# Two pairs of normalised rows, another order of the first projections, and query copies on ACT in a fused attention and expert kernel

**Trace summary.** The page is one execution under the profiler, slowest core; times in us unless marked ns, Lnnn a source line. Parts: engine busy times, 40 slices in busy tenths (PEclk is TensorE's granted clock), DMA queues, the critical chain, the costliest instruction groups (busy, mean ns, idle before and its releaser), DMA issues.

```text
span 152.2 us, 2663 instructions
## 1 busy us (share of the span) xinstructions
PE 143.4 (94%) x846; PEld 107.8 (71%) x846; DVE 113.9 (75%) x327; ACT 94.2 (62%) x189; POOL 88.5 (58%) x124
## 2 busy tenths in 40 slices
PE   7698899999999999999899999989999999999991
PEld 2246576557786678887678987767878888888880
DVE  3779899768564269669978972625996999999973
ACT  3267769358689976179334367659895865775600
POOL 8779999999987999799477452350000033033030
PEclk9999999999999999999999999999999999999998
DMA  4997748992001776000000000000002690000002
GB/s 163 335 277 197 164 94 277 328 298 76 4 2 22 267 249 227 0 0 0 2 4 0 0 0 4 0 0 0 0 6 72 184 277 26 0 0 0 4 0 69
DMA packets 8093, 13.81 MB, mean 91 GB/s; under 512 B 1224, under 2 KB 2248, under 8 KB 8016
## 3 DMA queue, kind: packets, MB, share of 16 engines
q1 hardware_dynamic: 7392, 13.06, 28.1%
q0 software_dynamic: 288, 0.30, 0.9%
q10 hardware_dynamic: 400, 0.30, 0.7%
HBM read 11.86 MB, written 0.28 MB: 80 GB/s over the span
## 4 chain that ended last, share of the span: by engine, by line
PE 70%; DVE 15%; issue 5%; DMA 4%; ACT 2%; POOL 1%; POOLq 1%; DVEq 0%; SPq 0%
PE ps L1301 65%; DMA q_st<-h_lo 2%; DVE x L1075 2%; DMA x_sb<-in_x 2%; DVE w_hi L1212 1%; DVE ps L928 1%; PE ps L1367 1%; POOL root L452 1%; DVE part L1248 1%; ACT big L836 1%; POOLq L120 1%; DVE h_lo L977 1%; DVE x L1257 1%; DVE h_lo L1212 1%; DVE xn L896 1%
## 5 line engine op out<-in xcount | busy, mean ns | idle before, releaser
L486 POOL TENSOR_TENSOR o_sb<-o_sb,part 128x512 f32<-128x512 f32 x5 | 6.9, 1382 | 38.1 <-DVE part L1248 32.5
L928 DVE CUSTOM_DVE_ANT_0 ps<-ps,mask 128x512 f32<-128x512 f32 x32 | 22.1, 702 | 5.0 <-PE ps L1301 4.8
L836 ACT ACTIVATE big<-ps,early_sb 128x512 f32<-128x512 f32 x32 | 20.7, 682 | 8.1 <-PE ps L1301 8.1
L616 ACT ACTIVATE big<-ps 128x1024 f32<-128x1024 f32 x16 | 16.4, 1027 | 6.3 <-PE ps L1301 6.0
L1301 PE MATMUL ps<-q_st,k_st 128*128 128x256 f32 x64 | 18.3, 374 | 0.0
L1301 PE MATMUL ps<-k_st,q_st 96*128 96x512 f32 x32 | 14.2, 454 | 1.5 <-DVE mx L928 1.1
L1301 PE MATMUL ps<-maskT,identb 128*128 128x512 bf16 (+3 forms) x42 | 15.0, 357 | 0.0
L1301 PE MATMUL ps<-w_hi,h_hi 128*128 128x512 f32 (+1 forms) x36 | 14.1, 392 | 0.0
L1301 PE MATMUL ps<-w_lo,h_hi 128*128 128x512 f32 (+1 forms) x36 | 13.2, 368 | 0.0
L1212 DVE TENSOR_TENSOR h_lo<-big,h_hi 128x512 fp32r<-128x512 f32 x16 | 12.5, 811 | 0.9 <-ACT h_hi L844 0.6
L1301 PEld LDWEIGHTS ps<-q_st,k_st 128*128 128x128 f32 x64 | 12.5, 195 | 0.9
(11 more groups left out here) (261 smaller groups left out, 392.1 us busy)
## 6 DMA issues: line engine op xcount, KB each, us to landing
w_raw<-in_chunks SPq DMA_DIRECT2D x12, 256.0 KB, 6.4
w_raw<-w_rows SPq DMA_DIRECT2D x8, 256.0 KB, 4.5
adj_sb<-in_adj SPq DMA_DIRECT2D x4, 256.0 KB, 5.0
k_raw<-in_chunks SPq DMA_DIRECT2D x4, 256.0 KB, 3.4
big<-in_chunks SPq DMA_DIRECT2D x4, 256.0 KB, 3.6
late_sb<-in_late SPq DMA_DIRECT2D x1, 540.5 KB, 5.7
q_raw<-in_chunks SPq DMA_DIRECT2D x2, 256.0 KB, 5.4
early_sb<-in_early SPq DMA_DIRECT2D x1, 387.0 KB, 3.9
```

What stands on the lines that cost most here:

```text
L486: nc.gpsimd.tensor_tensor(acc[:, :], acc[:, :], part[:, e % 2, :], ALU.add).then_inc(S["acc_made"], 1)
L616: nc.scalar.activation(big[:, 2 * h:2 * h + 2, :], ps[:, b:b + 2, :], ACT.Exp, scale=DH ** -0.5)\
L836: nc.scalar.activation(whole[:, c, :], ps[:, (c + 1) % 4, :], ACT.Gelu, bias=e_("fb1", i, E * KT)).then_inc(S["h_act"], 1)
L928: nc.vector.tensor_tensor_reduce(out=ps[:, n % 2, :], in0=ps[:, n % 2, :], in1=mask[:, t, :], scale=1.0, scalar=-3e38, op0=ALU.add, op1=AL ...
```

**Old kernel.**

| what | value |
|---|---|
| device time, median of 3 runs (lowest to highest) | 154.18 us (153.84 to 154.86) |
| profiled execution: its own time, and its span | 153.97 us, 152.2 us |
| busy: PE, DVE, ACT, POOL | 143.4, 113.9, 94.2, 88.5 us |
| PE busy in 3.0 to 10.5, 10.5 to 17.4, 17.4 to 48.0 us | 6.29 of 7.50, 5.80 of 6.90, 30.19 of 30.60 us |
| PE busy in 48 to 76, 76 to 100, 100 to 152.2 us | 27.52 of 28.00, 23.56 of 24.00, 47.99 of 52.20 us |
| chain that ended last, by engine | PE 70%, DVE 15%, issue 5%, DMA 4% |
| DVE, first statistics of four tiles, their means, the base of the power | 0.87, 0.38, 0.17 us |
| ACT, one copy of 32x256 from PSUM | 0.36 us |
| ACT, issue of two query DMAs (12.10 us on) | 1.17 us |

**Task.**

```python
def _L0_gnn_ref(h_target, h_neigh, adjacency, edge_types, Wq, bq, Wk, bk, Wv, bv, Wo, bo, E):
    msg = h_neigh[None, :, :] + E[edge_types]
    q = (h_target @ Wq.T + bq).reshape(Bt, H, DH)            # 512 rows, 8 heads of 16
    k = (msg @ Wk.T + bk).reshape(Bt, Bn, H, DH)
    v = (msg @ Wv.T + bv).reshape(Bt, Bn, H, DH)
    scores = jnp.einsum('bhd,bnhd->bhn', q, k) / np.sqrt(DH).astype(np.float32)
    attn = masked softmax of scores by the adjacency
    out = jnp.einsum('bhn,bnhd->bhd', attn, v).reshape(Bt, d)
    return out @ Wo.T + bo

x = x + _L0_gnn_ref(_layernorm(x, axis=-1), ...)             # the diff acts here ...
x = x + _L0_ffn_ref(_layernorm(x, axis=-1)[None], L0_ffn_W1, L0_ffn_b1, L0_ffn_Wg, L0_ffn_bg, L0_ffn_Wd, L0_ffn_bd)[0]
                                                             # ... and on bd, the biases of the 8 experts, here
x = x + _L1_gnn_ref(_layernorm(x, axis=-1), adj, L1_gnn_Wq, L1_gnn_Wk)
x = x + _L1_ffn_ref(_layernorm(x, axis=-1)[None], L1_ffn_Wg, L1_ffn_bg, L1_ffn_W1, L1_ffn_b1, L1_ffn_W2, L1_ffn_b2)[0]
```

**Patch.** The first layer norm goes in two pairs of tiles, with a power for each, and DVE adds the messages between them. The keys of all heads are projected before the first queries, and the keys of head 1 after them. The first four units are tiles 0 and 1 of head 0, then of head 1. The queries of pair 1 are stacked by ACT copies, half of the columns at a time, and no longer by DMAs. Unit 4 stands ahead of the first transposes of maxima. On POOL the low part of the expert biases comes behind the power of the second layer norm's first pair, and one weight chunk is split behind the next power and not ahead of it.

```diff
--- before.py
+++ after.py
@@ -63,7 +63,7 @@
 
 
 
-POWERS = [("ln1", T), ("ln2a", 2), ("ln2b", 2), ("f0", 1), ("f1", 1), ("f2", 1), ("f3", 1),
+POWERS = [("ln1a", 2), ("ln1b", 2), ("ln2a", 2), ("ln2b", 2), ("f0", 1), ("f1", 1), ("f2", 1), ("f3", 1),
           ("ln4a", 2), ("ln4b", 1), ("ln4c", 1)]
 POWER = {}
 N_POWERS = _place(POWER, POWERS)
@@ -71,7 +71,7 @@
 
 
 
-PROJ = {"k0": 2, "k1": 3, "q0a": 7, "k": 6, "q": 2, "q0b": 4}
+PROJ = {"k0": 2, "k": 6, "q0a": 7, "k1": 3, "q": 2, "q0b": 4}
 PROJ_NO = {name: i for i, name in enumerate(PROJ)}
 TURN_BANKS = [4, 5]
 V_BANKS = [3, 7]
@@ -270,7 +270,7 @@
 
         names = """ld_x ld_base ld_all ld_keys ld_wv ld_late ld_rows ld_ones ones_made ones_first st_out mask_made msg_made identb_made
             sel_made ln1 ln2 ln4 fr pr_mm pr_hi pr_lo v_mm v_made v_biased xT1_tr xT1 mt_tr mt_made sa
-            rowmax negm_made nm_tr nm_in sb_mm exp1 pv1 o_copied o_tr o_normed at_tr at_copied op_mm x1_made
+            rowmax negm_made nm_tr nm_in sb_mm exp1 pv1 q1_made o_copied o_tr o_normed at_tr at_copied op_mm x1_made
             xT2_tr xT2_lo xT2 h0_mm h0_act h0_hi h0_lo lg0_mm lg0_shift lg0_act gate0 gm2 combined
             f_tr f_copied kq_mm q_copied kq_ss kq_max kq_root kq_normed kq_tr
             kq_copied at2_mm exp2 pv2 x3_made xT4_tr xT4_hi xT4_lo y_half h_mm h_act h_hi_s h_hi_a
@@ -302,8 +302,6 @@
 
             k, i = divmod(n, 4)
             hf, p = divmod(k, PAIRS)
-            if k == 0:
-                return hf, p, i // 2, i % 2
             return hf, p, 2 * hf + i % 2, i // 2
 
         def half_cols(i):
@@ -386,7 +384,6 @@
             sp.wait_ge(S["zeroed_k"], 1)
             stack_keys_hi(sp, 2)
             stack_keys_lo(sp, 2)
-            stack_queries_lo(sp, 1)
             stack_keys_hi(sp, 3, (2,))
             stack_keys_lo(sp, 3)
             stack_queries_hi(sp, 2)
@@ -486,7 +483,8 @@
                 nc.gpsimd.tensor_tensor(acc[:, :], acc[:, :], part[:, e % 2, :], ALU.add).then_inc(S["acc_made"], 1)
 
             pool.wait_ge(S["zeroed"], 1)
-            power("ln1")
+            power("ln1a")
+            power("ln1b")
             pool.wait_ge(S["ld_base"], 16)
             nc.gpsimd.tensor_scalar(identb[:, :], ident, 1.0, 0.0, ALU.mult, ALU.add).then_inc(S["identb_made"], 1)
 
@@ -518,26 +516,26 @@
             nc.gpsimd.tensor_tensor(w1_lo, l_("w1"), w1_hi, ALU.subtract).then_inc(S["w1_made"], 1)
             nc.gpsimd.tensor_tensor(xbo[:, :, :], x_sb[:, :, :], r_("bo").unsqueeze(1).to_broadcast([P, T, D]),
                                     ALU.add).then_inc(S["xbo_made"], 1)
-            low = slice(BLOCK, 2 * BLOCK)
-            pool.wait_ge(S["bd_hi"], 1)
             pool.wait_ge(S["xbo_made"], 1)
-            nc.gpsimd.tensor_tensor(bd_st[low, :], bd_sb[low, :], bd_st[low, :], ALU.subtract)\
-                .then_inc(S["bd_made"], 1)
-            pool.wait_ge(S["bd_made"], 1)
             wg = l_("wg0").rearrange("p (k e) -> p k e", k=KT)
             then(nc.gpsimd.tensor_scalar(wg_st[:, :, 0:E], wg, 1.0, 0.0, ALU.mult, ALU.add))
             nc.gpsimd.tensor_tensor(wg_st[:, :, E:2 * E], wg, wg_st[:, :, 0:E], ALU.subtract)\
                 .then_inc(S["wg_made"], 1)
             power("ln2a")
             pool.wait_ge(S["ln2"], 2)
+            low = slice(BLOCK, 2 * BLOCK)
+            pool.wait_ge(S["bd_hi"], 1)
+            nc.gpsimd.tensor_tensor(bd_st[low, :], bd_sb[low, :], bd_st[low, :], ALU.subtract)\
+                .then_inc(S["bd_made"], 1)
+            pool.wait_ge(S["bd_made"], 1)
             then(nc.gpsimd.tensor_scalar(wg1_st[:, 0:E], l_("wg1"), 1.0, 0.0, ALU.mult, ALU.add))
             nc.gpsimd.tensor_tensor(wg1_st[:, E:2 * E], l_("wg1"), wg1_st[:, 0:E], ALU.subtract)\
                 .then_inc(S["wg1_made"], 1)
-            for c in range(WD_CHUNKS, 14):
+            for c in range(WD_CHUNKS, 13):
                 split(c)
             power("ln2b")
             pool.wait_ge(S["ln2"], 4)
-            for c in range(14, 21):
+            for c in range(13, 21):
                 split(c)
             power("f0")
             split(21)
@@ -594,6 +592,18 @@
                 nc.scalar.copy(maskT[:, n, half_cols(hf)], ps[:, MT_BANKS[hf], :].bitcast(BF16)
                                .rearrange("p (n q) -> p n q", n=T)[:, n, :]).then_inc(S["mt_made"], 1)
 
+            def second_queries(hf, blocks):
+
+                src = slice(BLOCK, 2 * BLOCK)
+                for b in blocks:
+                    if b == 2:
+                        act.wait_ge(S["pr_lo"], PROJ_NO["q"] + 1)
+                    else:
+                        act.wait_ge(S["pr_hi"], PROJ_NO["q"] + 1)
+                    part_ = proj_lo if b == 2 else proj_hi
+                    nc.scalar.copy(q_st[b * BLOCK:(b + 1) * BLOCK, 1, half_cols(hf)], part_[src, 1, half_cols(hf)])\
+                        .then_inc(S["q1_made"], 1)
+
             def first_ones(h):
                 b = slice(3 * BLOCK, 4 * BLOCK)
                 nc.scalar.copy(k_st[b, h, :], ident[b, 3 * BLOCK + h:3 * BLOCK + h + 1].to_broadcast([BLOCK, N]))\
@@ -662,22 +672,23 @@
             project_hi("k0", k_st[:, 0, :], e_("bk0", 0, 2))
             act.wait_ge(S["ld_base"], 16)
             turned(0)
-            project_hi("k1", k_st[:, 1, :], e_("bk0", 1, 2))
+            project_hi("k", proj_hi[:, 0, :], e_("bk"))
             project_hi("q0a", q_st[:, 0, half_cols(0)], e_("bq0"), half_cols(0))
             turned(1)
-            project_hi("k", proj_hi[:, 0, :], e_("bk"))
+            project_hi("k1", k_st[:, 1, :], e_("bk0", 1, 2))
             act.wait_ge(S["zeroed_k"], 1)
             stack_keys_hi(act, 3, (0,))
             project_hi("q", proj_hi[:, 1, :], e_("bq"))
+            second_queries(0, (0, 1))
             project_hi("q0b", q_st[:, 0, half_cols(1)], e_("bq0"), half_cols(1))
-            stack_queries_hi(act, 1)
+            second_queries(0, (2,))
             values_copy(0)
-            first_ones(2)
             mask_copy(0)
             max_into_queries(0)
             values_copy(1)
+            first_ones(2)
+            exponentials(0)
             first_ones(3)
-            exponentials(0)
             max_into_queries(1)
             exponentials(1)
             exponentials(2)
@@ -702,6 +713,8 @@
                     act.wait_ge(S["ld_bd"], 16)
                     nc.scalar.copy(bd_st[0:2 * BLOCK, :], bd_sb).then_inc(S["bd_hi"], 1)
                 exponentials(2 * k + 1)
+                if k == 2:
+                    second_queries(1, (0, 1, 2))
             rows_high(0)
 
             act.wait_ge(S["warmed"], 1)
@@ -903,12 +916,14 @@
                 scaled(src, dst, tiles, name, done)
 
             dve.wait_ge(S["ld_x"], 16)
-            statistics(x_sb, range(T))
-            variances(range(T), "ln1")
-
+            statistics(x_sb, [0, 1])
+            variances([0, 1], "ln1a")
             dve.wait_ge(S["ld_keys"], 16)
             nc.vector.tensor_scalar(msgT[:, :], e_("hnT"), e_("e1"), None, ALU.add).then_inc(S["msg_made"], 1)
-            scaled(x_sb, xn, range(T), "ln1", S["ln1"])
+            statistics(x_sb, [2, 3])
+            variances([2, 3], "ln1b")
+            scaled(x_sb, xn, [0, 1], "ln1a", S["ln1"])
+            scaled(x_sb, xn, [2, 3], "ln1b", S["ln1"])
 
             def low_part(name, rows_, dst, high, bias, cols=slice(0, N)):
 
@@ -979,11 +994,14 @@
 
             second, third = slice(BLOCK, 2 * BLOCK), slice(2 * BLOCK, 3 * BLOCK)
             every = slice(0, P)
-            for a in range(2):
+            def first_keys_low(a):
                 low_part(f"k{a}", second, k_st[second, a, :], k_st[second, a, :], e_("bk0", a, 2)[second, :])
+
+            first_keys_low(0)
+            low_part("k", every, proj_lo[:, 0, :], proj_hi[:, 0, :], e_("bk"))
             low_part("q0a", third, q_st[third, 0, half_cols(0)], q_st[third, 0, half_cols(0)], e_("bq0")[third, :],
                      half_cols(0))
-            low_part("k", every, proj_lo[:, 0, :], proj_hi[:, 0, :], e_("bk"))
+            first_keys_low(1)
             row_max(0)
             low_part("q", every, proj_lo[:, 1, :], proj_hi[:, 1, :], e_("bq"))
             row_max(1)
@@ -1318,7 +1336,7 @@
             def values(i):
 
                 pe.wait_ge(S["ld_wv"], 16)
-                pe.wait_ge(S["pr_lo"], PROJ_NO["k1" if i == 0 else "q0a"] + 1)
+                pe.wait_ge(S["pr_lo"], PROJ_NO["k1"] + 1)
                 for t in (2 * i, 2 * i + 1):
                     to = ps[:, V_BANKS[i], (t % 2) * 2 * P:(t % 2 + 1) * 2 * P]
                     last = mm(to, msgT[:, tok(t)], e_("wv"))
@@ -1343,13 +1361,17 @@
 
                 hf, p, t, a = a_unit(n)
                 if p == 0:
-                    pe.wait_ge(S["pr_lo"], PROJ_NO["q0b" if hf else "q0a"] + 1)
+                    pe.wait_ge(S["pr_lo"], PROJ_NO["q0b" if hf else ("k1" if a else "q0a")] + 1)
                 elif hf == 0 and n % 2 == 0:
 
                     h = 2 * p + a
```

(14 more changed lines are left out.)

**Effect.** The kernel needs nearly the same time, 0.50% more.

The changed kernel takes 154.95 us (median of 20 runs, 154.51 to 158.03) against 154.17 us before (20 runs, 153.59 to 155.19): ratio 1.0050, 95% interval 1.0031 to 1.0068. It is 0.8 us slower, where 0.3 us faster was forecast. The profiled execution took 154.95 us, with a span of 153.1 us (before 153.97 and 152.2). Two of the 20 runs of the changed kernel, 157.86 and 158.03 us, were in a slower state of the chip with a lower granted clock (0.986 and 0.989), and all ratios here compare fast runs alone.

A forecast was written before the change was run, and what follows sets the result against it. It took TensorE's fixed order to bound the kernel where the change acts, with 1.1 us idle as ceiling. Head -0.5, rows +0.3, power -0.1 summed to -0.3, so 153.9 us, between 152.9 and 155.0.

The forecast's parts named there:

- The start of the attention: Head, TensorE and DVE: queries there near 13.8 us by ACT copies, so an earlier start; -0.5 us in the sum.
- +0.3 for rows scaled later: Split layer norm: second pair's statistics precede scaling, so rows are scaled from about 6.45 us, not 6.17; TensorE passes on 0.3.
- Unit 4, forecast for 15.5 us: TensorE: unit 4, held by the values' matmuls and the third maximum, can start near 15.5 us, before 15.92.
- The power: POOL, behind the biases' low part: starts at 46.80 us, DVE's base written only at about 46.7; 0.1 us gained.
- The biases' low part: POOL, now behind the power: ends near 50.7 us, just before the first GELU at 51.1 that waits for it.
- the rival that it delays the GELU: Strongest slower case: rows' 0.3 us passes in full, head gives nothing, low part delays GELU some 0.5 us; 155.0 us.
- The later splits have idle time to absorb them.: POOL behind the moved low part: later weight splits fit into idle time; no cost entered in the sum.

**Why the prediction was wrong.**

The forecast was 153.9 us, a gain of 0.3; measured were 154.95 against 154.17, a loss of 0.8. The main cause is that the change to POOL's order put POOL's weight splits (the subtractions that make the weights' low parts) beside four subtractions of DVE on the path that sets the end, which took 3.25 us in all and not 2.31; with that part of the change undone the kernel took 154.14 us (0.9986 of before, against 1.0050 for the whole change). A second cause, from outside everything that the diff computes, is a load of instruction code that now falls onto the store of the gate weights: with four empty instructions more on DVE, which move that load away, the changed kernel took 154.43 us (1.0008).

- **The start of the attention: right in sum.** The sum had -0.5 us there and +0.3 for rows scaled later, 0.2 net. Measured were 0.29 us at DVE's addition of the attention's output (45.29 us before, 45.00 after) and 0.41 at its subtractions near 72 us. The terms came otherwise. The +0.3 stood on the messages' load, awaited until 5.12 us in the trace before. That was one late landing: with the new start the messages began at 4.42 to 4.52 us in five profiled executions, and with the old one at 4.80 and 4.99 in two others, with no wait for the load. So the rows were scaled from 5.69 us, where 6.45 was forecast and 6.17 stood before. Unit 4, forecast for 15.5 us, started at 15.34, held by a DMA of keys; in the other four executions with the new start it started at 14.64 to 15.03, and yet at 45 us none was more than 0.02 us ahead of the changed kernel. That the net is near the forecast is in part luck. In one execution of the kernel with POOL's new order alone, unit 4 waited 1.57 us for the query DMA, a wait that the copies on ACT take away.
- **The power: nothing, where 0.1 was forecast.** It started 0.08 us behind DVE's base in both orders. The biases' low part ended at 50.38 us, ahead of the GELU at 50.84, as forecast, so the rival that it delays the GELU did not happen. That rival's 155.0 us, close to the 154.95 measured, was met by chance: none of its three steps (rows late, no gain at the start, a late GELU) took place.
- **The step that failed: "The later splits have idle time to absorb them."** Ahead of the power POOL now idles 2.91 us, time that the low part had filled at no cost, and everything behind it is later by that work. POOL had idle time for it, but that time, near 73 to 75 us, was also when DVE made the low parts of the second half's hidden rows: 3.25 us for four subtractions and not 2.31, with POOL's own at 0.92 and not 0.74. Behind them TensorE waited 0.97 us for DVE's additions. With POOL's old order and the rest of the change the subtractions took 2.15 us, that wait was gone, and DVE's last division behind the second attention came at 96.57 and not 97.59 us; the whole 1.0 us went through to there. Against before the loss there is less, 0.12 us, as 0.4 us of it is the first stage's gain given back, and as before the first of the subtractions already overlapped with a split and TensorE waited 0.48 us for it.
- **The overlap itself.** With both at work the splits started 0.88 us apart and not 0.70, and the subtractions took twice their time. The Trainium skill, SBUF — State Buffer, section "SBUF: two separate sides", says that DVE and GpSimd share one pair of ports under an exclusive lock, which a DVE operation with two inputs in SBUF wants against a GpSimd operation that reads SBUF. The traces agree in kind for the subtractions. They do not show a lock for whole operations, as one split and one subtraction after the other would be 1.1 us (0.70 and, by the four in 1.62 us, 0.40). DVE's additions of the experts, with one input in PSUM, took 3.04 us for eight both with splits beside them and without. With the splits moved away from the subtractions these took 1.62 us and the last division came 0.62 us earlier, but the splits now met another operation of DVE, which took 1.34 us and not 0.60, and the ratio fell by only 0.0016, within the noise.
- **What the forecast did not look for: the store.** SP stores the gate weights, waits, and reads them back spread; before, TensorE had no hole behind it. In the changed kernel a code packet of 0.62 us starts among the store's packets, the store is waited for 2.2 us and not 1.4, and TensorE stands still for 0.62 us ahead of the third expert's output. One empty instruction on DVE brought the same to the kernel before in a smaller size (store 2.1 us, hole 0.2 us, ratio 1.0028, whose interval takes in 1); four took it away from the changed one (store 1.1 us, no hole).
- **The sum.** With both causes gone the kernel took 153.27 us, 0.9969 of before (0.9947 to 0.9991), about -0.5 us, where the forecast had -0.2 without the power. Not all of it is the new start: in the traces that kernel is 0.20 us ahead of before at 72 us and 0.75 at the last division, and TensorE's 0.48 us wait for a subtraction, which only the kernel before shows, lies in between. That wait is a matter of how one split falls: with one DVE instruction more the kernel before does not have it. The two causes do not simply add: the store is worth 0.0042 with POOL's new order and 0.0017 with the old one. These ratios are within each other's noise, but the traces say the same: from the last division to the end of the span 55.5 and 54.7 us, against 55.0 and 54.7. With the new order the hole was 0.62 us and the read back was waited for 3.0 us, with the old one 0.16 and 2.7; why is open.

**What to carry to other kernels.**

Idle time of an engine that is not the bottleneck is free only if nothing critical runs beside it that it disturbs: before moving DVE's or POOL's SBUF work in time, look at what the other of the two does in the new place. Work that fills a wait at no cost should stay there, even when the wait's end is the thing to be hastened; here the move gained nothing and cost 1.0 us up to the second attention. A figure from one trace is one execution: the load that was awaited until 5.12 us there had landed earlier in seven others. A short DMA round trip on the critical path needs slack, as adding or removing a single instruction elsewhere can bring a code load onto it; a few empty instructions are a cheap test of whether a surprising half per cent is of that kind.

**What the runs showed of the hardware.**

- An 8 KB packet of code that started among the packets of a 16 KB store made the wait for the store 2.0 to 2.2 us in three kernels (the changed one, that with POOL's old order, and the one before with one DVE instruction more). Where the code packets had ended ahead of the store it was 1.1 us (the three kernels with four instructions more); where one started 0.2 us ahead of the store's first packet and the next 0.1 to 0.3 us behind its last, 1.4 us (the kernel before) and 1.6 us (POOL's new order alone).
- Four DVE subtractions of 128x256 with both inputs in SBUF took 1.62 us alone and 3.25 beside POOL's subtractions of the same shape.
- One DVE operation with a single large input in SBUF is slowed by POOL's subtractions too: two scalings of 128x128 took 1.34 us beside them and 0.60 without.
